# Inversion steps spread over GpSimd's gaps, the transposed copy on VectorE, and a projection moved ahead of a product

### What does this kernel compute?

```python
q = _silu(_dwconv_causal(x @ Wq, conv_q_w, conv_q_b))
k = _silu(_dwconv_causal(x @ Wk, conv_k_w, conv_k_b))
v = _silu(_dwconv_causal(x @ Wv, conv_v_w, conv_v_b))
alpha = jax.nn.sigmoid(x @ Wa + ba)
beta = jax.nn.sigmoid(x @ Wb + bb)
def step(S, inp):
    qt, kt, vt, at, bt = inp
    err = jnp.einsum('bhvk,bhk->bhv', S, kt) - vt
    S = at[..., None, None] * S - bt[..., None, None] * err[..., None] * kt[:, :, None, :]
    o = jnp.einsum('bhvk,bhk->bhv', S, qt)
    return (S, o)
o = (o - mu) * jax.lax.rsqrt(var + 1e-05) * ln_w + ln_b
g = jax.nn.sigmoid(x @ Wg).reshape(B, T, H, DV)
return (o * g).reshape(B, T, H * DV) @ Wo
```

### What was edited?

The 30 elimination steps, before cut into 12 pieces by an estimate of their cost, are placed by count: `PAIRS` gives for each phase how many stand at each of five places. Four of the places follow one of the four sums of shifted keys and queries (`add_shifted`), the fifth is the end of the slot's list. No step stands between the power and the gating any more. The memset of the diagonal is done ahead of the first elimination step and counted by the same semaphore, so a batch counts 57 marks. The transposed copy of the inverses is taken from GpSimd and given to VectorE, in phase 3 behind the third convolution and ahead of the sum that ends chunk 1's output. On TensorE the first half of the gate projection changes places with the second output product.

```diff
+CUTS = 2 * (BLK - 2) + 1
+PAIRS = ((0, 0, 1, 1, 6),
+         (1, 1, 1, 1, 6),
+         (1, 1, 1, 1, 6),
+         (1, 1, 0, 0, 0))
 def eliminations():
+    order = iter(range(BLK - 2, 0, -1))
+    return [[[next(order) for _ in range(n)] for n in row] for row in PAIRS]
...
-                    for t in parts[part]:
+                    for t in parts[ph][place]:
...
-                    if part == PIECES - 1:
-                        pool.wait_ge(Z["cut"], past(2 * (BLK - 2) * turn))
-                        pool.tensor_tensor(outer[:, 0:1], half_neg[:, 0:1], half_neg[:, 0:1], ALU.add)
-                        pool.tensor_copy(invT[:].rearrange("p (t j) -> p t j", j=BLK), block3.rearrange("p j t -> p t j")).then_inc(Z["inv"], 1)
...
                 elif s < STEPS:
-                    eliminate(0), add_shifted(0), add_shifted(1), eliminate(1), add_shifted(2), add_shifted(3)
+                    add_shifted(0), eliminate(0), add_shifted(1), eliminate(1), add_shifted(2), eliminate(2), add_shifted(3), eliminate(3)
                     if n is not None:
                         powers()
-                    eliminate(2), add_shifted(4)
+                    add_shifted(4)
...
-                    eliminate(3)
+                    eliminate(4)
...
+                def turned_inverses():
+                    dve.wait_ge(Z["cut"], past(CUTS * turn))
+                    dve.tensor_copy(invT[:].rearrange("p (t j) -> p t j", j=BLK), inv[:].rearrange("p (j t) -> p t j", t=BLK)).then_inc(Z["inv"], 1)
...
                     conv(2)
+                    if turning:
+                        turned_inverses()
                     if n is not None:
                         second_out()
                     conv(3)
...
                     if middle:
                         state()
+                    if middle:
+                        proj_g(0)
                     if rear:
                         second_out()
-                    if middle:
-                        proj_g(0)
                     proj_v(0), proj_v(1)
```

More of the change, by code:

```diff
@@ L139, in unit @@
     return [(2 * (v % 2) + m, v // 2, half) for m in range(2)], 1
-PIECES = 4 * BATCH - 4
-SHARE = (2, 5, 0, 2, 2, 5, 0, 2, 2, 4, 0, 0)
-def eliminations():
[L147 to L153, removed]
+CUTS = 2 * (BLK - 2) + 1
[3 more added lines that the diff above has]
+         (1, 1, 0, 0, 0))
+def eliminations():
+    order = iter(range(BLK - 2, 0, -1))
+    return [[[next(order) for _ in range(n)] for n in row] for row in PAIRS]
 class Chain:
@@ L863, in add_shifted, with eliminate @@
                     pool.tensor_tensor(dst, dst, shifted[:, u % 2, :, 1:], ALU.add).then_inc(Z["sumk" if u < 4 else "sumv"], 1)
-                def eliminate(piece):
-                    part = BATCH * ph + piece - 2
-                    if not live or not 0 <= part < PIECES:
+                def eliminate(place):
+                    if not live:
                         return
-                    if part == 0:
-                        pool.wait_ge(Z["blocks"], past(16 * 4 * (turn - 1) + 16 * 4))
-                    for t in parts[part]:
+                    for t in parts[ph][place]:
                         w = BLK - 1 - t
-                        c0 = 2 * (BLK - 2) * (turn - 1) + 2 * (BLK - 2 - t)
-                        if t < BLK - 2:
+                        c0 = CUTS * (turn - 1) + 1 + 2 * (BLK - 2 - t)
+                        if t == BLK - 2:
+                            pool.wait_ge(Z["blocks"], past(16 * 4 * (turn - 1) + 16 * 4))
+                            pool.memset(inv[:, 0:BLK * BLK:BLK + 1], 1.0).then_inc(Z["cut"], 1)
+                        else:
                             pool.wait_ge(Z["cut"], past(c0))
@@ L880, in eliminate @@
                         pool.tensor_tensor(block3[:, 0:t, t + 1:], block3[:, 0:t, t + 1:], prod, ALU.add).then_inc(Z["cut"], 1)
-                    if part == 0:
-                        pool.memset(inv[:, 0:BLK * BLK:BLK + 1], 1.0)
-                    if part == PIECES - 1:
-                        pool.wait_ge(Z["cut"], past(2 * (BLK - 2) * turn))
-                        pool.tensor_tensor(outer[:, 0:1], half_neg[:, 0:1], half_neg[:, 0:1], ALU.add)
-                        pool.tensor_copy(invT[:].rearrange("p (t j) -> p t j", j=BLK), block3.rearrange("p j t -> p t j")).then_inc(Z["inv"], 1)
                 def powers():
@@ L909, in slot @@
                         weight(s - 1)
-                    injected(s), eliminate(0), add_shifted(2), add_shifted(3), eliminate(1)
-                    eliminate(2), eliminate(3)
+                    injected(s), eliminate(0), eliminate(1), add_shifted(2), eliminate(2), add_shifted(3), eliminate(3), eliminate(4)
                 elif s < STEPS:
-                    eliminate(0), add_shifted(0), add_shifted(1), eliminate(1), add_shifted(2), add_shifted(3)
+                    add_shifted(0), eliminate(0), add_shifted(1), eliminate(1), add_shifted(2), eliminate(2), add_shifted(3), eliminate(3)
                     if n is not None:
                         powers()
-                    eliminate(2), add_shifted(4)
+                    add_shifted(4)
                     if n is not None:
@@ L934, in slot @@
                     eliminate(1)
+                    eliminate(2), eliminate(3)
                     if n is not None:
@@ L1618, in slot @@
                 rt, old = drained(s), drained(s - 1)
+                turning = ph == BATCH - 1 and 0 <= turn - 1 < STEPS // BATCH
                 def routed(part):
```

### Where does the old version spend its time?

The page is one execution under the profiler, slowest core; times in us unless marked ns, Lnnn a source line. Parts: engine busy times, 40 slices in busy tenths (PEclk is TensorE's granted clock), DMA queues, the critical chain, the costliest instruction groups (busy, mean ns, idle before and its releaser), DMA issues.

```text
span 3158.2 us, 65711 instructions
## 1 busy us (share of the span) xinstructions
PE 2652.7 (84%) x21856; PEld 2161.5 (68%) x21872; DVE 2253.1 (71%) x5574; ACT 2146.7 (68%) x5247; POOL 2029.7 (64%) x2171
## 2 busy tenths in 40 slices
PE   6889889646579999999999999999999999877753
PEld 3555555425458788887878888788787888756642
DVE  5777778575457776776767767667677677679876
ACT  4767776424358777878878778788787787755631
POOL 3544554333667778787786877868768787676442
PEclk9999999667789999999999999999999999988975
DMA  2000000014577676776767666676776767633311
GB/s 98 0 0 0 0 0 0 3 55 108 137 188 206 159 203 153 193 195 160 202 155 193 191 172 180 175 190 179 178 185 177 194 162 192 163 84 99 82 28 53
DMA packets 750315, 402.08 MB, mean 127 GB/s; under 512 B 406867, under 2 KB 686163, under 8 KB 749910
## 3 DMA queue, kind: packets, MB, share of 16 engines
q1 hardware_dynamic: 750038, 398.59, 48.4%
HBM read 263.80 MB, written 134.62 MB: 126 GB/s over the span
## 4 chain that ended last, share of the span: by engine, by line
PE 40%; DVE 16%; POOL 15%; issue 14%; ACT 12%; DMA 1%; SPq 1%; POOLq 0%; DVEq 0%; ACTq 0%
PE bank L2051 16%; PE bank L2219 7%; PE bank L2102 4%; ACT acc L1116 3%; POOL outer L877 3%; PE bank L2082 3%; POOL ors L890 3%; POOL prob L776 2%; POOL inv L880 2%; ACT shifted L1114 2%; DVE acc L1646 2%; POOL acc L863 2%; POOL oT L896 2%; PE bank L2167 2%; DVE ostat L1705 2%
## 5 line engine op out<-in xcount | busy, mean ns | idle before, releaser
L863 POOL TENSOR_TENSOR acc<-acc,shifted 128x510 f32<-128x510 f32 x384 | 585.0, 1524 | 460.6 <-DVE acc L1646 458.7
L1646 DVE SCALAR_TENSOR_TENSOR acc<-bank,conv_w,acc 128x254 f32<-128x254 f32 (+1 forms) x1536 | 630.1, 471 | 190.1 <-ACT acc L1116 189.5
L2051 PE MATMUL bank<-x_k,w_kq 128*128 128x256 f32 x2048 | 507.8, 398 | 25.3 <-DMA x_k<-xT_scratch 25.3
L1114 ACT ACTIVATE shifted<-bank,conv_w 128x255 f32<-128x255 f32 x768 | 366.0, 476 | 136.7 <-issue 66.9
L2051 PEld LDWEIGHTS bank<-x_k,w_kq 128*128 128x128 f32 x2048 | 387.4, 196 | 90.0 <-DMA x_k<-xT_scratch 15.2
L1116 ACT ACTIVATE acc<-bank,conv_b,conv_w 128x256 f32<-128x256 f32 x768 | 438.5, 571 | 0.0
L776 POOL TENSOR_TENSOR prob<-prob,rinv 128x512 f32<-128x512 f32 x192 | 201.8, 1054 | 266.3 <-DVE rinv L1442 266.1
L2219 PE MATMUL bank<-w_o,oT 128*128 128x256 f32 x1024 | 249.4, 389 | 80.8 <-POOL oT L896 79.2
L880 POOL TENSOR_TENSOR inv<-inv,outer 128x30 f32<-128x30 f32 (+14 forms) x480 | 285.8, 595 | 37.6
L877 POOL TENSOR_TENSOR outer<-inv 128x30 f32<-128x30 f32 (+14 forms) x480 | 264.8, 552 | 35.9 <-DMA inv<-D_scratch 7.9
L2219 PEld LDWEIGHTS bank<-w_o,oT 128*128 128x128 f32 x1024 | 188.4, 193 | 122.8 <-issue 99.3
(11 more groups left out here) (243 smaller groups left out, 5849.8 us busy)
## 6 DMA issues: line engine op xcount, KB each, us to landing
abc<-decay_scratch SPq DMA_DIRECT2D x64, 512.0 KB, 5.2
MTm<-M_scratch SPq DMA_DIRECT2D x128, 256.0 KB, 3.4
kqm<-q_scratch SPq DMA_DIRECT2D x64, 512.0 KB, 4.9
knm<-k_scratch SPq DMA_DIRECT2D x64, 258.0 KB, 4.0
x_k<-xT_scratch SPq DMA_DIRECT2D x64, 256.0 KB, 2.9
q_scratch<-kq SPq DMA_DIRECT2D x128, 128.0 KB, 3.1
q_scratch<-kq SPq DMA_DIRECT2D x64, 256.0 KB, 3.6
D_scratch<-LM SPq DMA_DIRECT2D x256, 64.0 KB
```

The source lines that it names most:

```text
L863: pool.tensor_tensor(dst, dst, shifted[:, u % 2, :, 1:], ALU.add).then_inc(Z["sumk" if u < 4 else "sumv"], 1)
L1114: act.activation(shifted[:, u % 2, i % 2, 1:], pj[:, 0:SEQ - 1], ACT.Copy, scale=conv_w[:, kind, bass.ds(head, 1), TAPS - 2:TAPS - 1].rear ...
L1646: dve.scalar_tensor_tensor(out=acc[:, kind, i, t:], in0=pj[:, 0:SEQ - t], scalar=wcol, in1=acc[:, kind, i, t:], op0=ALU.mult, op1=ALU.add) ...
L2051: mm = pe.matmul(dst[:, i * SEQ:(i + 1) * SEQ], w[:, k, head * DK:(head + 1) * DK], x[:, k, :], start=(k == 0), stop=(k == CT - 1))
```

### How fast was the old version?

| | |
|---|---|
| median time of 3 runs (lowest, highest) | 3161.95 us (3159.72, 3165.29) |
| the profiled execution: time, span | 3159.97 us, 3158.2 us |
| busy: TensorE matmul, VectorE, ScalarE, GpSimd | 84%, 71%, 68%, 64% of the span |
| elimination, L877 and L880, 480 each | 264.8 us and 285.8 us busy on GpSimd |
| transposed copy L886, five in the stretch of 1500 to 2100 us | 1979 ns mean |
| power L890, 64 | 2539 ns mean |
| length of four slots in a row, phases 3, 0, 1, 2 | 31.82, 34.06, 33.79, 33.38 us |

### What was expected?

TensorE's list with one latency loop was taken to set the 56 steady slots' period. From 133.05 to 131.1 us per four slots, times 14, gives 27 us, less 7 us for large steps: 20 us, so 3142 us, between 3100 and 3162.

### Did it help?

Faster: a run takes 0.81% less time than it did.

The changed kernel took 3135.68 us (median of 4 runs, 3134.94 to 3137.51), against 3161.86 us for the kernel before in the same comparison: a ratio of 0.9919 (95% interval 0.9906 to 0.9932), 26.2 us less. The forecast was 3142 us.

What follows compares the result with a forecast made beforehand.

Steps and rivals of the forecast that it cites:

- The steps behind the power stand in the slot's loop: 56 steady slots: moving the steps into gaps ahead of the power brings three slots to 31.82 us, 5.8 us per four slots.
- The gate projection ahead of the second output product: TensorE, every steady slot: the move starts the transposes some 0.95 us later, making slots about 32.8 us, 131.1 us per four.
- Two terms within that 0.95 us: Product delayed by 1.89 us projection less 0.59 us idle, about 1.3 us; then 0.35 us slack before the transposes taken off.
- the 0.35 us of slack: Normalisation ended at 1675.30 us, TensorE began transposing its result at 1675.65: 0.35 us taken off the product's delay.
- A large step ahead of the power overruns its wait: GpSimd: largest step estimated at 1.4 us in a 1.17 us wait; some 0.25 us in two slots of four, 7 us.
- The feared way to slower: Step still running holds up VectorE's subtraction and the power some 1.2 us, two slots of four; about 3168 us; slower 0.14.
- The copy on VectorE costs nothing: GpSimd's 1.97 us copy goes to VectorE in one slot of four, ahead of an addition that waits anyway; counted as nothing.
- The forecast gain of 20 us: Steady slots: 1.95 us per four slots, times 14, 27 us; less 7 us for large steps leaves 20 us.
- Filling and draining are even: Slots outside the 56 steady ones: filling and draining held to be even, nothing counted for them.

### Why was the prediction right, and by which terms?

The time was forecast as 3142 us, within 3100 to 3162, and measured as 3135.68 us. The main cause of the gain is the placing of the elimination steps, and more than half of what it gives is lost again to the gate projection's move. With the steps placed in the gaps alone the kernel took 3087.5 us, 73 us less than the 3160.7 us of before; with the projection's move added to that it took 3136.0 us, 48.5 us more; the copy's engine changed nothing in the kernel with the move (3136.0 us on GpSimd, 3135.7 us on VectorE).

- "The steps behind the power stand in the slot's loop, and taking them out brings all four slots down to the 31.82 us of the phase that has none, 5.8 us per four slots." Right: with the placing alone the four slots lasted 127.65 us in place of 133.05, a gain of 5.40 us. TensorE's wait for the gating in these slots fell from 5.9 to 0.3 us.
- "The gate projection ahead of the second output product delays the product, VectorE's chain behind it and so the transposes, by some 0.95 us per slot." Right in sign and nearly in size: phase 3, where the old list had no steps to remove, grew from 31.82 to 32.71 us, by 0.89 us. Moved alone on the old kernel, the projection made it slower, 3245.6 us, by 85 us: about 50 us of this delay (0.90 us in every slot), most of the rest a lower granted clock of TensorE at the end of some slots. The move does fill TensorE's 0.6 us wait ahead of the product, but a 0.6 us wait on the engine was exchanged for about 0.9 us on the loop that sets the slot.
- Two terms within that 0.95 us were wrong and offset each other, so that it came close by luck. The product came 0.97 us later and not 1.3 us: 1.89 us is the length of the projection's row, but rows of TensorE overlap, and the product behind it started 1.73 us after it (1647.98 to 1649.71 us in the changed kernel); the gap that it filled was, from start to start, 0.76 us and not 0.59 us. And the 0.35 us of slack that I took off, between the end of the normalisation and the transposes of its result, did not help: TensorE is stopped earlier in its list, twice by 0.6 to 0.9 us. The second half of the value projection waits for the bank that the fourth convolution reads, and the keys' transposes for the bank that the fifth reads; both convolutions stand in VectorE's list behind the sum that the product delays. I had followed the data from the product to the transposes, but not the banks that VectorE frees on the way. This is read from the waits in the trace; no run gave these operations another bank.
- "A large step ahead of the power overruns its wait of 1.17 us and costs 0.25 us in two slots of four." Right in kind, a little large: phases 1 and 2 lasted 32.97 and 32.79 us, against 32.71 us for phase 3, which has no step there, and 32.70 us for phase 0, whose step is small. That is 0.35 us per four slots, or 14 x 0.35 = 5 us in place of 7.
- The feared way to slower, in which VectorE's subtraction begins under such a step and holds it up for 1.2 us, did not come. It was VectorE that was held, and briefly. From the chain of work of the changed kernel, phase 0 (first two rows) and phase 1 (last two rows), the variance and the subtraction on VectorE:

```profile
1688.02 0.17 DVE ovar L1713
1688.19 1.13 DVE o L1714
...
1720.72 0.43 DVE ovar L1713
1721.15 1.13 DVE o L1714
```

  From the timeline of the same kernel, phase 2 (first two rows) and phase 1 (last row), the step on GpSimd and the variance:

```profile
1622.17 0.57 POOL L878 TENSOR_TENSOR inv<-inv,outer 128x198 f32<-128x198 f32 x1
...
1622.52 0.25 DVE L1713 TENSOR_SCALAR ovar<-omom 128x8 f32<-128x8 f32 x1
...
1720.44 0.68 POOL L878 TENSOR_TENSOR inv<-inv,outer 128x228 f32<-128x228 f32 x1
```

  The variance, a small operation that the subtraction and the power wait for, took 0.43 us in phase 1, 0.25 us in phase 2 and 0.17 us in phase 0. In phases 1 and 2 GpSimd's step had started first, and the variance ended 0.03 us after it (1721.15 and 1721.12 us; 1622.77 and 1622.74 us). The 0.26 and 0.08 us more are the whole cost of the two phases. The Trainium skill says, in "SBUF — State Buffer", section "Who interferes with whom", that issue order decides which of VectorE and GpSimd is held; these rows agree, since the step that started first was not held.
- "The copy on VectorE costs nothing since VectorE waits there." Right for the changed kernel, but only because of the delay that the other part brings. With the projection back in its place, the slot of phase 3 with the copy on VectorE lasted 32.07 us, with the copy on GpSimd 31.83 us (1621.34 to 1653.17 us), and the kernels took 3091.4 and 3087.5 us. Those two times have ranges that overlap, so the traces are the better evidence: the difference is 0.22 to 0.25 us in each of the 13 groups whose slots stand whole in the chain of work, which makes 14 x 0.24 = 3 us.

The sum as it should have been: 5.4 us gained (with the overrun of the large steps taken off) and 4 x 0.88 = 3.5 us lost per four slots, 14 x 1.88 = 26 us. The forecast gain of 20 us was 6 us short since it took the delay and the overrun a little too large.

"Filling and draining are even" was wrong in its parts. The two profiled spans differ by 25.0 us. The first slot that solves for a chunk 1 starts at 952.07 us before and 948.33 us after, 3.7 us earlier. From there to the start of slot 63, the last steady one, it is 1766.4 us before and 1738.1 us after, 28.3 us less: 25.1 us of it as in the four slots above, and 3.2 us from two early slots of the old kernel that lasted 35.73 and 35.58 us in place of 34.05, with TensorE's granted clock at 0.76 and 0.77 at their ends. From the start of slot 63 to the end of the span it is 439.8 us before and 446.8 us after, 7.0 us more. So draining cost 3.3 us more than filling gave, and in these two executions the two long slots of the old kernel made up for it. Why draining takes longer, no run here isolates.

### What carries over to other kernels?

When work of one engine is moved ahead to fill a wait, look at who stands behind what it displaces: a wait of 0.6 us on the busiest engine was worth less than 0.9 us of delay for a product whose result runs through four engines before the slot can end. Follow from the displaced operation not only its data but also the buffers that the engines behind it free late, since these stop the busy engine first. A phase of the same loop that lacks the work in question (here phase 3) is a measured forecast of what removing that work gives, and a part of a change that seems free next to another part may cost something without it (here the copy on VectorE, 0.24 us in one slot of four).

### What did the hardware show besides?

- GpSimd's gating of 512 elements per partition took 1.27 us alone and 2.98 us when it started 0.38 us into VectorE's 2.30 us scan (1660.85 us, L1648). Over the program the gating rose from 182.2 to 255.0 us of busy time, while the elimination's two operations fell from 264.8 and 285.8 to 238.6 and 252.9 us, as their places moved out of the time in which VectorE normalises and scans: before, a product of 108 elements that started 0.32 us into the scan (1708.96 us, L877) took 2.25 us, and after, in its new place, 0.37 us (1702.17 us, L875). The lines of the changed kernel's page (line, engine, operation, count, busy us, mean ns):

```profile
L888 POOL TENSOR_TENSOR oT<-oT,gT 128x512 f32<-128x512 f32 x128 | 255.0, 1995 | 56.8 <-ACT oT L1187 56.8
...
L878 POOL TENSOR_TENSOR inv<-inv,outer 128x30 f32<-128x30 f32 (+14 forms) x480 | 252.9, 527 | 37.6
...
L875 POOL TENSOR_TENSOR outer<-inv 128x30 f32<-128x30 f32 (+14 forms) x480 | 238.6, 497 | 19.7
```

- With the projection's move alone on the old kernel, TensorE's granted clock was 0.76 on the average from 1632.90 to 1640.00 us, a mix of its two levels of 1.2 and 2.4 GHz, which made 5.43 us of work last 7.10 us. The engine had been idle for 1.90 us just before. Earlier in the same execution an idle time of 2.42 us at the same place, ahead of 1185.01 us, was followed by a stretch at 1.00. The kernel before shows both as well: an idle time of 2.35 us ahead of 1714.34 us was followed by 5.44 us at 1.00, and one of 2.35 us ahead of 1045.97 us by this (stretch us, length us, busy us and instructions of PE, PEld, DVE, ACT, POOL; granted TensorE clock, DMA share, GB/s):

```profile
1045.97:1053.08 7.11, 7.11 (x32) 5.74 (x35) 0.69 (x1) 2.71 (x5) 6.72 (x10) 0.76 0.91 253
```

  So the length of that idle time alone does not decide it, and what does, no run here isolates.
